# First pair's keys and queries selected from the common projection, and three turns of the mixtures placed anew, in a four-layer kernel on eight cores

## The chip, the cores and the metric

One Trainium2 chip, all eight of its NeuronCores, one launch. Every core computes its own 256 tokens from start to end and no core waits for another. The metric is the device time of the slowest core in microseconds (us). Before the change it is 195.61 us, the median of three runs (195.59 to 195.64).

## What is computed

Two sequences of 1024 tokens with 128 channels go through four residual layers, each on a layer norm of its input:

```
x = x + attn_a(norm(x))     # 16 heads of 8 channels, every token sees all 1024, grouped linear maps
x = x + ffn(norm(x))        # mixture: 8 experts, 128 -> 512 -> 128, the best 2 of 8 weighed per token
x = x + attn_b(norm(x))     # 16 heads, buckets of 64 tokens that see their own and the one before, then an MLP
x = x + ffn(norm(x))        # the same mixture again
```

In `attn_a`, `qkv = grouped_linear(x)`, `softmax(q*scale @ k.T) @ v`, then a grouped projection. In `ffn`, `logits = x @ router.T`, the softmax of the two highest is the combine weight of these two experts and 0 of the others, and `out = sum_e combine[:, e] * (gelu(x @ w1[e].T + b1[e]) @ w2[e].T + b2[e])`. All eight experts are computed for all tokens.

## The kernel before

**Tiling.** A core owns 256 tokens. Through the first attention and the first mixture it also carries 64 tokens of its neighbour (the halo), so these stages work on 320 columns (`TQ`, the tiles `COLS0` of 128, 128 and 64 tokens), and on 256 (`COLS1`) afterwards. Heads are taken two at a time, as eight pairs.

**First attention.** Keys and queries are needed to more than bf16 accuracy but multiplied in bf16: each is split into three bf16 parts (a copy rounds, a matmul with minus the identity, `less`, takes the rounded part off again in PSUM, the rest is copied, and so on), and the parts are laid in six blocks of rows, so that one bf16 product of 50 rows gives the score to about float32. The split is done once for all pairs (`partk`, `partq`; `do_all_k`, `do_all_q`, `do_less_k`, `do_less_q`) and a product with a 0/1 matrix, `selk{p}` or `selq{p}`, picks a pair's rows out of the parts (`do_kstack`, L1213; `do_qstack`, L1225). Only pairs 1 to 3 are picked in this way; pairs 4 to 7 go through DRAM (`kst`, `qst`). Pair 0 has a projection of its own, with the weights' columns repeated in all six blocks (`wk0`, `wq0`) and a subtraction with `lessk`, `lessq` (L1151 to L1179): it is ready before the common one has begun.

For each pair the row maximum of the scores is taken first: `do_max` (L1260) fills two banks with scores, VectorE reduces 1024 columns (L1032), five such columns for pairs 0 and 1; `join_max` (L1006) and two small GpSimd instructions (L726, L728) follow, and the maximum is turned into two rows of the queries by `do_turn` (L1302), copied by ScalarE and VectorE (L843, L1042). Only then can the pair's scores be computed (L1359) and exponentiated (ScalarE, L869), in five units of two. `do_pv` (L1325) multiplies with the values.

**Order.** Nothing is scheduled by a program: each engine runs a list in order. TensorE runs `AHEAD`, then, per pair and unit, the scores and what `SCHEDULE` lists for that unit. VectorE runs the same list's maxima, turns and norms; ScalarE runs exponentials and the copies of what was stacked. Stacks after pair 1 and the values `v` (L1236) all pass through one PSUM bank, `OB`, each waiting until the one before it is copied out (`ob_free`).

**Mixture** (class `Mixture`, L382). `tensor` computes `up(0)`, then `up(e)` and `down(e - 1)` for e = 1 to 8, each as three float32r products per chunk (high and low parts of activations and of weights). Beside it, ScalarE applies GELU (L500), VectorE and ScalarE split the result (L534, L509, L546), VectorE weighs an expert's result with its combine weights (`weigh`, L549 to L555, into `yw`), and GpSimd adds the weighed results of experts 0 to 5 to `acc` (L651). The combine weights are transposed at `COMBINE_AT = (2, 0)`, after the first chunk of `up(2)` (L409 to L413), copied by ScalarE (L517 to L519), and sent through DRAM to all partitions (`sync`, `CB`). `acc` is turned back into token rows within `down(7)` (L442 to L447), experts 6 and 7 after it (L481 to L487):

```
for e in range(ADDED, E):
    pe.wait_ge(S("y_weighed"), e0 + e + 1)
    for t, at, k in self.cols:
        ins = nc.tensor.matmul(sums("nb")(t, k), yw[e % 2][:, at:at + k], ident, start=False, stop=(e == E - 1),
                               skip_group_check=True)
```

The next stage's statistics (L285) or, in the second mixture, the final copies (L971) start on each tile's turned sum.

Of the kernel before, what the change touches and what calls it, by code (L numbers as in the profile page):

```python
# [63 lines left out]
def max_rows(j):  # L64
# [9 lines left out]
FIRST = dict(ident=P, wk0=P, wq0=P, onecol=4)  # L74
SECOND = dict(wq=P, wk=P, wv=P)
LATER = dict(wpa=P, bpa=P, rw=E, b1e=E * FC, colb=12, mask4=4, hm=2,
             wqkvb=3 * P, bvb=P, bob=P, b2b=P, wob=P, w1b=FF, w2b=FC * P)
HALVES = dict(identb=P, less=P, lessk=2 * P, lessq=2 * P, causal=P, tri=E * E)
ON_CHIP = 4
SELECTS = {f"{name}{p}": 3 * P for p in range(1, ON_CHIP) for name in ("selk", "selq")}  # L80
# [10 lines left out]
    first=([("v", 0), ("max", 1, 2)], [("qstack", 2)], [("max", 1, 3), ("kstack", 2, 0), ("max", 1, 4), ("kstack", 2, 1)],  # L91
           [("max", 2, 0), ("kstack", 3, 0)], [("turn", 1), ("max", 2, 1), ("v", 1), ("max", 2, 2)]),
# [24 lines left out]
def extras(p, u):  # L117
# [3 lines left out]
    for kind, *of in SCHEDULE[row][u]:  # L121
# [6 lines left out]
        if kind == "pv":  # L128
# [32 lines left out]
def build(nc, dram, out):  # L161
    with ExitStack() as ctx:
# [19 lines left out]
        ident, wk0, wq0, onecol = (c1[k] for k in FIRST)  # L182
        wq, wk, wv = (c4[k] for k in SECOND)
# [5 lines left out]
        lessk, lessq = (c3[k].rearrange("p (s m) -> p s m", s=2) for k in ("lessk", "lessq"))  # L189
# [23 lines left out]
        with ExitStack() as one:  # L213
# [5 lines left out]
            with ExitStack() as early:  # L219
                partq = sb("partq", [P, 3, TQ], BF16, early)  # L220
                partk = sb("partk", [P, 3, N], BF16, early)
                first_q = sb("first_q", [P, 2, TQ], BF16, early)
                first_k = sb("first_k", [P, 2, N], BF16, early)
# [146 lines left out]
        COMBINE_AT = (2, 0)  # L370
        ADDED = E - 2
        TURN_SUM_AT = (E - 1, 0)

# [8 lines left out]
        class Mixture:  # L382
# [12 lines left out]
            def tensor(self, pe):  # L395
# [19 lines left out]
                def down(e):  # L415

                    if e >= len(YB):
                        pe.wait_ge(S("y_weighed"), e0 + e - len(YB) + 1)
# [8 lines left out]
                    for half in range(2):  # L427
# [53 lines left out]
                for e in range(ADDED, E):  # L481
                    pe.wait_ge(S("y_weighed"), e0 + e + 1)
                    for t, at, k in self.cols:
                        ins = nc.tensor.matmul(sums("nb")(t, k), yw[e % 2][:, at:at + k], ident, start=False, stop=(e == E - 1),  # L484
                                               skip_group_check=True)
                        if e == E - 1:
                            ins.then_inc(self.sem("y_turned"), 1)  # L487
# [1158 lines left out]
```

## Time and profile before

| | |
|---|---|
| median of three runs | 195.61 us |
| the profiled execution: time, span of its slowest core | 195.31 us, 193.5 us (core 3) |
| spans of the eight cores | 190.4 to 193.5 us |
| TensorE busy | 177.4 us, 92% |
| VectorE, ScalarE, GpSimd busy | 138.9, 127.6, 55.9 us (72, 66, 29%) |
| chain that ended last | TensorE 69%, ScalarE 15%, VectorE 8% |

Times of the rows below are microseconds from the start of core 3's span. In a timeline row the first number is the start, the second the duration of the merged pieces (`x6` is six instructions), and the bracket is idle time of that engine before it and who ended it. A row's `L` is the line of the program.

### The profile page before, as it was taken

How to read it: one execution, taken by the hardware profiler on the slowest of the kernel's cores; microseconds unless marked ns; L12 is line 12 of the kernel's file. 1: busy time of each engine (PE TensorE's matmuls, PEld its weight loads, DVE VectorE, ACT ScalarE, POOL GpSimd, SP SyncE). 2: the span in 40 equal slices, each digit the busy share in tenths (PEclk: the TensorE clock that was granted, in tenths of full speed). 3: DMA queues.
4: the chain of work that ended last, by engine and by line, in shares of the span. 5: the costliest groups of instructions: out<-in, count | busy, mean ns of one | idle time of the engine just before them, and what ended most of it. 6: DMA issues, size and time to landing. Idle time of an engine off the chain costs nothing.

```text
span 193.5 us, 4159 instructions; the slowest of 8 cores (190.4 to 193.5 us)
## 1 busy us (share of the span) xinstructions
PE 177.4 (92%) x1582; PEld 111.8 (58%) x1582; DVE 138.9 (72%) x280; ACT 127.6 (66%) x269; POOL 55.9 (29%) x108
## 2 busy tenths in 40 slices
PE   7398988988989999899999999999999889999994
PEld 2152352422322322335497999975877576989993
DVE  1825987878899899316687889964988515867991
ACT  2215777877997987984579578822587562877851
POOL 0400000000048989992110005403240142200440
PEclk9759999999999999999999999999999999999999
DMA  5800122310840333333000620000000000006000
GB/s 111 248 14 0 39 71 60 71 69 18 292 167 0 112 110 112 108 112 108 0 2 6 157 114 5 0 0 0 3 0 3 0 5 0 0 4 217 0 0 27
DMA packets 5134, 11.44 MB, mean 59 GB/s; under 512 B 412, under 2 KB 3316, under 8 KB 4760
## 3 DMA queue, kind: packets, MB, share of 16 engines
q1 hardware_dynamic: 5116, 11.20, 18.5%
q8 instruction: 12, 0.20, 0.4%
q14 instruction: 6, 0.05, 0.1%
HBM read 10.53 MB, written 0.67 MB: 58 GB/s over the span
## 4 chain that ended last, share of the span: by engine, by line
PE 69%; ACT 15%; DVE 8%; issue 2%; DMA 2%; POOL 1%; SPq 0%; DVEq 0%; ACTq 0%
PE ps L424 13%; PE ps L406 12%; PE ps L1334 9%; ACT EX L869 7%; PE ps L1359 4%; DVE mx L1032 4%; PE ps L1289 3%; PE ps L356 3%; PE ps L1426 3%; PE ps L1435 2%; DMA X<-in_x 2%; PE ps L1153 2%; PE ps L1449 1%; PE ps L484 1%; PE ps L1183 1%
## 5 line engine op out<-in xcount | busy, mean ns | idle before, releaser
L1032 DVE TENSOR_REDUCE mx<-ps 128x2 f32<-128x1024 f32 x40 | 47.7, 1222 | 5.3 <-PE ps L1289 3.0
L869 ACT ACTIVATE EX<-ps 128x512 f32<-128x512 f32 x80 | 44.2, 598 | 6.6 <-PE ps L1359 5.4
L500 ACT ACTIVATE G<-ps,later 128x320 f32<-128x320 f32 (+1 forms) x64 | 27.4, 496 | 11.7 <-PE ps L406 11.7
L546 DVE TENSOR_TENSOR GL<-G,GH 128x640 fp32r<-128x640 f32 (+1 forms) x32 | 26.3, 832 | 2.6 <-ACT GH L509 1.1
L1334 PE MATMUL ps<-EX,Vs 128*9 128x320 f32 x256 | 22.6, 434 | 0.4 <-ACT KA L830 0.3
L356 PE MATMUL ps<-warmth 128*128 128x512 bf16 x63 | 19.3, 409 | 2.0 <-DVE warmth L975 1.2
L651 POOL TENSOR_TENSOR acc<-acc,yw 128x320 f32<-128x320 f32 (+1 forms) x12 | 9.9, 822 | 32.7 <-DVE yw L554 31.9
L406 PE MATMUL ps<-XH,WH 128*128 128x320 f32 (+1 forms) x64 | 19.3, 301 | 0.0
L406 PE MATMUL ps<-XH,WL 128*128 128x320 f32 (+1 forms) x64 | 18.9, 296 | 0.0
L406 PE MATMUL ps<-XL,WH 128*128 128x320 f32 (+1 forms) x64 | 18.9, 295 | 0.0
L424 PE MATMUL ps<-GH,WH 128*128 128x320 f32 (+1 forms) x64 | 18.2, 299 | 0.0
L738 POOL TENSOR_TENSOR WL<-WR,WH 128x256 fp32r<-128x256 f32 x24 | 17.5, 731 | 1.9
L424 PE MATMUL ps<-GH,WL 128*128 128x320 f32 (+1 forms) x64 | 17.9, 294 | 0.0
L1359 PE MATMUL ps<-QA,KA 50*128 50x64 bf16 (+1 forms) x256 | 15.7, 232 | 2.1 <-ACT EX L869 1.9
L1359 PEld LDWEIGHTS ps<-QA,KA 50*128 50x128 bf16 x256 | 6.7, 94 | 17.0 <-ACT EX L869 12.9
L351 POOL TENSOR_TENSOR rstd<-rstd,mhalf 128x1 f32<-128x1 f32 (+2 forms) x9 | 7.1, 788 | 31.0 <-DVE rstd L346 31.0
L424 PE MATMUL ps<-GL,WH 128*128 128x320 f32 (+1 forms) x64 | 14.0, 299 | 0.0
L726 POOL CAST mparts<-mf 128x6 bf16<-128x6 f32 (+2 forms) x8 | 1.5, 192 | 42.5 <-DVE mf L1006 42.5
L1289 PE MATMUL ps<-KA,QA 50*128 50x512 bf16 x64 | 12.2, 382 | 1.6 <-DVE mx L1032 0.8
L509 ACT ACTIVATE GH<-G 128x640 fp32r<-128x640 f32 (+1 forms) x18 | 12.3, 686 | 0.6
L424 PEld LDWEIGHTS ps<-GH,WH 128*128 128x128 f32 x64 | 12.1, 189 | 1.0 <-issue 0.5
L406 PEld LDWEIGHTS ps<-XH,WH 128*128 128x128 f32 x64 | 12.1, 189 | 0.1
(207 smaller groups left out, 320.8 us busy)
## 6 DMA issues: line engine op xcount, KB each, us to landing
WR<-in_ffn_w SPq DMA_DIRECT2D x8, 512.0 KB, 3.6
CB<-m_combs SPq DMA_DIRECT2D x1, 1280.0 KB, 7.6
later<-in_later SPq DMA_DIRECT2D x1, 1117.0 KB, 8.1
CB<-m_combs SPq DMA_DIRECT2D x1, 1024.0 KB, 6.2
selects<-in_selects SPq DMA_DIRECT2D x1, 576.0 KB, 7.4
X<-in_x SPq DMA_DIRECT2D x2, 256.0 KB, 4.0
kst<-partk SPq DMA_DIRECT2D x3, 128.0 KB
KA<-kst SPq DMA_DIRECT2D x2, 192.0 KB
```

The source lines that it names most:

```text
L356: nc.tensor.matmul(ps[:, bank, :], warmth[:, 0:P], warmth[:, :], start=True, stop=True)
L406: ins = nc.tensor.matmul(ps[:, UB[f], 0:n], a[:, e, 0, w], x[:, 0:n], start=(k == 0), stop=(k == 2))
L424: return nc.tensor.matmul(y, a[:, e, 1, f * P:(f + 1) * P], g[e % 2][:, f, 0:n], start=(f == 0 and k == 0), stop=(f == FC - 1 and k == 2))
L500: nc.scalar.activation(G[e % 2][:, f, 0:n], ps[:, UB[f], 0:n], ACT.Gelu, bias=b1e[:, e, f:f + 1]).then_inc(S("gelu_out"), 1)
L509: nc.scalar.activation(GH[e % 2][:, f:f + 2, 0:n], G[e % 2][:, f:f + 2, 0:n], ACT.Copy)\
L546: nc.vector.tensor_tensor(GL[e % 2][:, f, 0:n], G[e % 2][:, f, 0:n], GH[e % 2][:, f, 0:n], ALU.subtract)\
L738: nc.gpsimd.tensor_tensor(wl, raw, wh, ALU.subtract).then_inc(S("w_low"), 1)
L869: nc.scalar.activation(to, s, ACT.Exp).then_inc(S("exp_done"), 1)
L1032: nc.vector.tensor_reduce(to, ps[:, bank:bank + 2, :], AX, ALU.max, negate=True).then_inc(S("max_done"), 1)
L1289: nc.tensor.matmul(ps[:, bank + j, :], QA[head_rows(j), p, at:at + P], KA[head_rows(j), p, half], start=True, stop=True).then_inc(S(f"max_ ...
L1334: last = nc.tensor.matmul(ps[32 * h:32 * h + D + 1, OB, 0:TQ], Vs[:, k, 4 * q + h, :], EX[(2 * q + h // 2) % 3][:, k, h % 2, :], start=(k ...
L1359: ins = nc.tensor.matmul(ps[:, SB[(2 * f + j) % 3], i * n:i * n + n], KA[head_rows(j), p, s * P:(s + 1) * P], QA[head_rows(j), p, at:at + ...
```

## The change

It has two parts.

**Start of the first attention.** Pair 0's own projection, its subtraction and their copies are gone (`wk0`, `wq0`, `lessk`, `lessq`, `first_k`, `first_q`). The common projection takes their place and pair 0 is picked from its parts by three selecting products per half and three for the queries, as pairs 1 to 3 are. The first halves of the key parts and the query parts are copied by ScalarE, the second halves by VectorE. The order ahead of the first exponential now includes both stacks of pairs 0 and 1, the first values and one stack of pair 2; the schedule of pair 0 is lighter by these. One warming matmul ahead of the turn falls away for pairs 0 and 1. The selecting matrices come in two transfers, and transfers change order.

**Mixtures.** The combine weights are transposed one chunk later. Expert 6 is turned within the last half of `down(7)`, no longer after it. Expert 7 is weighed tile by tile, each tile turned as it is ready.

```
-AHEAD = [("max", 0, 0), ("max", 0, 1), ("all_k", 1), ("all_q",), ("less_k", 1, 0), ("less_k", 1, 1), ("max", 0, 2),
-         ("less_q", 1), ("less_k", 2, 0), ("less_k", 2, 1), ("max", 0, 3), ("less_q", 2), ("max", 0, 4),
-         ("kstack", 1, 0), ("kstack", 1, 1), ("qstack", 1), ("turn", 0), ("max", 1, 0), ("max", 1, 1)]
+AHEAD = [("less_k", 1, 0), ("less_q", 1), ("less_k", 1, 1), ("less_k", 2, 0), ("less_q", 2), ("less_k", 2, 1),
+         ("kstack", 0, 0), ("qstack", 0), ("kstack", 0, 1), ("max", 0, 0), ("kstack", 1, 0), ("max", 0, 1), ("kstack", 1, 1),
+         ("max", 0, 2), ("qstack", 1), ("max", 0, 3), ("v", 0), ("max", 0, 4), ("kstack", 2, 0), ("turn", 0),
+         ("max", 1, 0), ("max", 1, 1)]
...
-    first=([("v", 0), ("max", 1, 2)], [("qstack", 2)], [("max", 1, 3), ("kstack", 2, 0), ("max", 1, 4), ("kstack", 2, 1)],
-           [("max", 2, 0), ("kstack", 3, 0)], [("turn", 1), ("max", 2, 1), ("v", 1), ("max", 2, 2)]),
+    first=([("max", 1, 2), ("qstack", 2)], [("max", 1, 3), ("kstack", 2, 1)], [("max", 1, 4), ("kstack", 3, 0)],
+           [("max", 2, 0), ("v", 1)], [("turn", 1), ("max", 2, 1), ("max", 2, 2)]),
...
-STACK_BANK = {(1, 0): 0, (1, 1): 1}
-QSTACK_BANK = {1: 2}
+STACK_BANK = {(0, 0): 6, (0, 1): 7, (1, 0): 0, (1, 1): 1}
+QSTACK_BANK = {0: 3, 1: 2}
...
             for stage in range(3):
-                for i in range(2):
-                    c = slice(512 * i, 512 * i + 512)
-                    act.wait_ge(S("k0_ready"), 2 * stage + i + 1)
...
+                act.wait_ge(S("k_ready"), 2 * stage + 1)
+                nc.scalar.activation(partk[:, stage, 0:512], ps[:, 0, :], ACT.Copy).then_inc(S("k_copied0"), 1)
                 act.wait_ge(S("q_ready"), stage + 1)
                 nc.scalar.activation(partq[:, stage, :], ps[:, 2, 0:TQ], ACT.Copy).then_inc(S("q_copied"), 1)
...
             for stage in range(3):
-                to = QA[:, 0, :] if stage == 2 else first_q[:, stage, :]
-                ve.wait_ge(S("q0_ready"), stage + 1)
-                nc.vector.tensor_copy(to, ps[:, 4, 0:TQ]).then_inc(S("q0_copied"), 1)
+                ve.wait_ge(S("k_ready"), 2 * stage + 2)
+                nc.vector.tensor_copy(partk[:, stage, 512:1024], ps[:, 1, :]).then_inc(S("k_copied1"), 1)
...
+            for p in range(2):
+                for i in range(2):
+                    stack_out(p, i)
+            v_out(0)
+            stack_out(2, 0)
             turned(0)
...
-                keep_warm(1, bank + 1)
+                if p >= 2:
+                    keep_warm(1, bank + 1)
...
-        COMBINE_AT = (2, 0)
+        COMBINE_AT = (2, 1)
+        TURN_SEVENTH_AT = (E - 1, 1)
...
+                        if (e, half) == TURN_SEVENTH_AT:
+                            pe.wait_ge(S("y_weighed"), (E - 1) * self.r + ADDED + 1)
+                            for t, at, k in self.cols:
+                                nc.tensor.matmul(sums("nb")(t, k), yw[ADDED % 2][:, at:at + k], ident, start=False, stop=False,
+                                                 skip_group_check=True)
...
-                for e in range(ADDED, E):
...
+                for i, (t, at, k) in enumerate(self.cols):
+                    pe.wait_ge(S("y_last"), len(COLS0) * self.r + i + 1)
+                    nc.tensor.matmul(sums("nb")(t, k), yw[(E - 1) % 2][:, at:at + k], ident, start=False, stop=True,
+                                     skip_group_check=True).then_inc(self.sem("y_turned"), 1)
...
-                weigh(E - 1)
+                for t, at, k in self.cols:
+                    nc.vector.tensor_tensor(yw[(E - 1) % 2][:, at:at + k], ps[:, YB[(E - 1) % len(YB)], at:at + k],
+                                                  CB[:, E - 1, at:at + k], ALU.mult).then_inc(S("y_last"), 1)
...
             sp.dma_start(first[:, :], dram["first"]).then_inc(S("first_in"), 16)
+            sp.dma_start(halves[:, :], dram["halves"]).then_inc(S("halves_in"), 16)
+            soon = 4 * 3 * P
+            sp.dma_start(selects[:, 0:soon], dram["selects"][:, 0:soon]).then_inc(S("selects_soon"), 16)
             sp.dma_start(second[:, :], dram["second"]).then_inc(S("second_in"), 16)
-            sp.dma_start(halves[:, :], dram["halves"]).then_inc(S("halves_in"), 16)
-            sp.dma_start(selects[:, :], dram["selects"]).then_inc(S("selects_in"), 16)
+            sp.dma_start(selects[:, soon:], dram["selects"][:, soon:]).then_inc(S("selects_in"), 16)
```

## Rows read from the trace of the kernel before

**Rows 1.** Spans and mean granted clock of two cores.

```profile
core 3: 193.5 us, clock 0.982
...
core 7: 190.4 us, clock 1.000
```

**Rows 2.** Core 3 by stretch: length, engines' busy time (x), PEclk, DMA share, GB/s.

```profile
7.00:8.00 1.00, 0.22 (x1) 0.22 (x2) 1.00 (x5) 0.24 (x1) 0.76 (x1) 0.76 0.94 291
```

**Rows 3.** Timeline of TensorE, 0 to 32 us.

```profile
7.78 0.69 PE L1140 MATMUL ps<-first,XN 128*128 128x128 f32 x2 [2.41 <-DMA first<-in_first]
...
13.16 1.61 PE L1153 MATMUL ps<-XT,first 128*128 128x512 f32 x2
...
23.23 1.47 PE L1221 MATMUL ps<-partk,selects 128*128 128x512 bf16 x6
24.54 0.57 PE L1232 MATMUL ps<-partq,selects 128*128 128x320 bf16 x3
...
25.44 0.28 PE L1311 MATMUL ps<-halves,mparts 128*2 128x128 bf16 x4
```

**Rows 4.** Timelines of ScalarE and VectorE, 0 to 40 us.

```profile
24.09 1.33 ACT L830 ACTIVATE KA<-ps,first 128x512 bf16<-128x512 f32 x2 [1.08 <-PE ps L1221]
...
27.09 1.09 ACT L869 ACTIVATE EX<-ps 128x512 f32<-128x512 f32 x2 [0.86 <-PE ps L1359]
...
17.83 0.69 DVE L998 CAST partk<-ps 128x512 bf16<-128x512 f32 x1 [0.82 <-PE ps L1183]
18.43 6.20 DVE L1032 TENSOR_REDUCE mx<-ps 128x2 f32<-128x1024 f32 x5
...
25.14 0.49 DVE L1038 CAST QA<-ps 128x320 bf16<-128x320 f32 x1 [0.31 <-PE ps L1232]
```

**Rows 5.** Timelines of VectorE and ScalarE, 26 to 62 us.

```profile
34.44 1.23 DVE L1032 TENSOR_REDUCE mx<-ps 128x2 f32<-128x1024 f32 x1 [0.95 <-PE ps L1289]
...
35.87 0.43 ACT L843 ACTIVATE QA<-ps 2x320 bf16<-2x320 f32 x1
...
37.80 1.08 ACT L869 ACTIVATE EX<-ps 128x512 f32<-128x512 f32 x2
...
44.96 0.43 ACT L843 ACTIVATE QA<-ps 2x320 bf16<-2x320 f32 x1
...
52.21 0.43 ACT L843 ACTIVATE QA<-ps 2x320 bf16<-2x320 f32 x1
```

**Rows 6.** Timeline of all engines, end of the first mixture.

```profile
125.64 0.97 PE L446 MATMUL ps<-first,acc 128*128 128x128 f32 x6
...
126.55 0.56 PE L424 MATMUL ps<-GL,WH 128*128 128x320 f32 x2
...
127.53 0.45 PE L424 MATMUL ps<-GL,WH 128*128 128x320 f32 x2
...
128.03 0.49 DVE L554 TENSOR_TENSOR yw<-ps,CB 128x320 f32<-128x320 f32 x1 [0.81 <-PE ps L424]
...
129.25 0.88 DVE L285 BATCH_NORM_STATS2 st<-ps 128x6 f32<-128x128 f32 x3 [0.73 <-PE ps L484]
```

**Rows 7.** Timeline of all engines, end of the second mixture.

```profile
187.84 0.68 PE L446 MATMUL ps<-first,acc 128*128 128x128 f32 x4
...
188.30 0.50 PE L424 MATMUL ps<-GL,WH 128*128 128x256 f32 x2
...
189.00 0.28 PE L424 MATMUL ps<-GH,WL 128*128 128x256 f32 x1
...
189.24 0.50 PE L424 MATMUL ps<-GL,WH 128*128 128x256 f32 x2
...
189.78 0.42 DVE L554 TENSOR_TENSOR yw<-ps,CB 128x256 f32<-128x256 f32 x1 [0.60 <-PE ps L424]
...
190.78 0.50 ACT L971 ACTIVATE X<-ps 128x128 f32<-128x128 f32 x2 [3.77 <-PE ps L484]
```

**Rows 8.** Waits of TensorE's weight loads, 164.2 to 191 us: total, times, longest.

```profile
PEld ps L412 <- DVE comb L630: 0.3, 1, 0.3
```

More of the change, by code:

```diff
@@ L71 @@
 COLS1 = ((0, 0, P), (1, P, P))
-FIRST = dict(ident=P, wk0=P, wq0=P, onecol=4)
-SECOND = dict(wq=P, wk=P, wv=P)
+FIRST = dict(ident=P, wq=P, wk=P, onecol=4)
+SECOND = dict(wv=P)
 LATER = dict(wpa=P, bpa=P, rw=E, b1e=E * FC, colb=12, mask4=4, hm=2,
              wqkvb=3 * P, bvb=P, bob=P, b2b=P, wob=P, w1b=FF, w2b=FC * P)
-HALVES = dict(identb=P, less=P, lessk=2 * P, lessq=2 * P, causal=P, tri=E * E)
+HALVES = dict(identb=P, less=P, causal=P, tri=E * E)
 ON_CHIP = 4
-SELECTS = {f"{name}{p}": 3 * P for p in range(1, ON_CHIP) for name in ("selk", "selq")}
+SELECTS = {f"{name}{p}": 3 * P for p in range(ON_CHIP) for name in ("selk", "selq")}
 LN1G, LN1B, LN2G, LN2B, BQ, BKC, B1C = 0, 1, 2, 3, 4, 5, 6
@@ L181, in build @@
         second, c4 = packed("second", SECOND, F32)
-        ident, wk0, wq0, onecol = (c1[k] for k in FIRST)
-        wq, wk, wv = (c4[k] for k in SECOND)
+        ident, wq, wk, onecol = (c1[k] for k in FIRST)
+        wv = c4["wv"]
         wpa, bpa, rw, colb, mask4, hm = (c2[k] for k in ("wpa", "bpa", "rw", "colb", "mask4", "hm"))
@@ L847, in values_out @@
                 nc.scalar.activation(OT[:, q, :], ps[:, OB, 0:TQ], ACT.Copy).then_inc(S("o_out"), 1)
-            for i in range(2):
-                stack_out(1, i)
+            for p in range(2):
[3 more added lines that the diff above has]
+            stack_out(2, 0)
             turned(0)
@@ L1244, in _ @@
             do_all_k(0)
+            do_all_q()
+            do_all_k(1)
+            pe.wait_ge(S("halves_in"), 16)
             def slot_free(item):
@@ L1343, in _ @@
             DO = dict(filler=do_filler, kstack=do_kstack, qstack=do_qstack, max=do_max, turn=do_turn, norm=do_norm, pv=do_pv, less_k=do_less_k, less_q=do_less_q,
-                      v=do_v, warm=lambda n: keep_warm(n, MB[slot_of(("turn", PAIRS - 1))] + 1), all_k=do_all_k, all_q=do_all_q)
+                      v=do_v, warm=lambda n: keep_warm(n, MB[slot_of(("turn", PAIRS - 1))] + 1), all_q=do_all_q)
             for item in AHEAD:
@@ L1561, in selector @@
         return full.reshape(P, -1)
-    def taking_off(parts):
-        full = np.zeros((P, 2, P), f32)
-        for r, part in enumerate(parts):
-            for i in range(PAIR_ROWS):
-                row = row_of(i // D, r, i % D)
-                full[row, :part, row] = -1
-        return full.reshape(P, -1)
-    def repeated(w):
-        full = np.zeros((P, P), f32)
-        for r in range(NR):
-            for i in range(PAIR_ROWS):
-                full[:, row_of(i // D, r, i % D)] = w[:, i]
-        return full
     wqkv = blockdiag(a["L0_attn_a_w_qkv"])
@@ L1609 @@
     shared = {
-        "first": pack(FIRST, dict(ident=np.eye(P, dtype=f32), wk0=repeated(wqkv[:, P:2 * P]), wq0=repeated(wqkv[:, 0:P]),
-                                  onecol=onecol), f32),
-        "second": pack(SECOND, dict(wq=wqkv[:, 0:P], wk=wqkv[:, P:2 * P], wv=wqkv[:, 2 * P:]), f32),
+        "first": pack(FIRST, dict(ident=np.eye(P, dtype=f32), wq=wqkv[:, 0:P], wk=wqkv[:, P:2 * P], onecol=onecol), f32),
+        "second": pack(SECOND, dict(wv=wqkv[:, 2 * P:]), f32),
         "halves": pack(HALVES, dict(identb=np.eye(P, dtype=f32), less=-np.eye(P, dtype=f32),
-                                    lessk=taking_off(K_PARTS), lessq=taking_off(Q_PARTS),
                                     causal=causal, tri=rows(np.tril(np.ones((E, E), f32), -1).reshape(-1))), bf16),
-        "selects": pack(SELECTS, {f"{name}{p}": selector(parts, p) for p in range(1, ON_CHIP)
+        "selects": pack(SELECTS, {f"{name}{p}": selector(parts, p) for p in range(ON_CHIP)
                                   for name, parts in (("selk", K_PARTS), ("selq", Q_PARTS))}, bf16),
```

104 lines of the change are left out of this document (26 added, 78 removed).

## The prediction, made before the changed kernel had run

> **What bounds the kernel now.** I read the spans of the cores first, then the start of core 3 engine by engine, then the two places in each mixture that the diff touches. All eight cores do the same work, and the cores differ by what their clock did in the first 15 us: core 7 kept 2.4 GHz and ends at 190.4 us, core 3 fell to 1.2 GHz and ends at 193.5 us [rows 1]. The fall came half way through the slice from 7 to 8 us, whose mean is 0.76 [rows 2], while TensorE rested for 2.41 us between its warming matmuls and the first transpose [rows 3]. The slowest core sets the metric, so I work on core 3.
>
> From 18.43 us the start is VectorE's: five reductions back to back take 6.20 us [rows 4], then join, split and turn (25.44 us, [rows 3]), and the first exponential at 27.09 us [rows 4]. From its turn at 25.44 us pair 0 takes some 10 us to the copy of pair 1's turn at 35.87, pair 1 then 9.1 and pair 2 7.25 [rows 3, 5]. In the mixtures TensorE is the chain: its products follow one another with hardly a gap, and whatever is put between them moves the end.
>
> **The start, step by step.** The projections in float32 keep their place: K first half, Q, K second half, the last ending at 13.16 + 1.61 = 14.77 us [rows 3]. Taken away are pair 0's six copies by ScalarE, three by VectorE and its six subtractions; before, these were all that lay between 14.77 and the first reduction. Now the critical branch is the second half of the keys. A copy by VectorE takes 0.69 us [rows 4], a subtraction, of the size of one selecting matmul, 0.38 (six take 1.47, so one every 0.22 after the first 0.38 [rows 3]). With 0.04 per handover:
> - copy 14.81 to 15.50, subtraction to 15.93, copy to 16.66, subtraction to 17.09, copy to 17.82;
> - by then the first half is stacked (three matmuls, 0.82, from 16.93) and the queries too (0.57 [rows 3], to 18.17); the second half's stack issues right behind, at about 18.0, to 18.81;
> - ScalarE's copy into `KA`, about 0.69 (two take 1.33 [rows 4]), to 19.54; two score matmuls of 0.4, to 19.98; the reduction starts at 20.05.
>
> That is 1.6 us after 18.43. VectorE's copy of pair 1's queries (0.49 [rows 4]) now stands between the third and fourth reduction; before, it ran while GpSimd split the maximum. It adds 0.45. TensorE is never the later one here: between two reductions of 1.24 us it has one stack or the values and the next scores. So turn 0 comes at 25.44 + 1.6 + 0.45 = 27.5 us, 2.05 us late, and the first exponential at 29.15.
>
> What comes back: in pair 0's loop, between that exponential and pair 1's first one (37.80 [rows 5]), ScalarE had the first values, one stack and their waits to serve; these are now ahead of the turn, in ScalarE's idle time, and the long queue through bank `OB` is two items shorter. ScalarE now has ten exponentials of 0.54, four copies and a turn copy (0.45, 0.65, 0.65, 0.60, 0.45: 2.8 us). Without a wait, pair 1 starts at 29.15 + 5.4 + 2.8 = 37.35: so the start can gain 0.45 us at most. If nothing comes back it loses 2.05. I stepped the five units through with these durations: exponentials at 29.2, 30.9, 32.5, 34.4 and 36.3 (each held by the copy before it), turn 1 on TensorE at 36.0 with its copies out at 37.25, pair 1's first exponential at 37.9. That is 0.1 late, and from there the lists are as before. One stretch is unclear: before, VectorE's reduction at 34.44 came 0.95 us after the engine fell idle [rows 5], longer than its scores took; whether such a stall sits on the new path too I price at half of it either way. I take **+0.1** for the start, bounds -0.45 and +2.05.
>
> The transfers are nothing: `first`, the third in the queue, is in by 7.78 us [rows 3], and the two put right behind it, which pair 0 now needs, are used at 14.8 and 16.9 us. The stores of parts to DRAM start earlier, and their loads are needed for pair 4 only. The fallen warming matmul was not on the chain, see below for its other side.
>
> **The mixtures, step by step.** Expert 6's turn used to run behind the last product, under VectorE's weighing of expert 7. Now it stands ahead of the last two low products. In the first mixture the same kind of group, six matmuls at 125.64, holds the next product until 126.55: 0.91 us [rows 6]. The products around 127.53 wait for nothing, so `down(7)` ends at 127.98 + 0.91. Given back: the first tile of 128 columns is weighed in about 0.28 (0.49 for 320, 0.42 for 256 [rows 6, 7], so 0.28 on the same line) instead of 0.49, and its turn no longer queues behind expert 6's: 0.73 us lay between the weighing's end (128.52) and the statistics (129.25), but only 0.58 in the second mixture (190.20 to 190.78), where the queue was empty [rows 6, 7]. So 0.21 + 0.15 = 0.36 back, net **+0.55**. The other two tiles are weighed while the first is turned.
>
> In the second mixture four matmuls cost 188.30 - 187.84 = 0.46 [rows 7]; TensorE stood 0.12 before 189.24, which takes that much up; the shorter weighing gives 0.14. Net **+0.2**. Bounds for both together: -0.5 if the turns cost nothing, +1.4 if nothing is given back.
>
> The combine weights one chunk later: in the second mixture TensorE waited 0.3 for them [rows 8] and now has three products to do meanwhile; in the first it did not wait. Everything behind shifts: **-0.3**, bounds -0.3 and 0. The broadcast lands some 0.35 later; the first weighing has more than that to spare behind it in both mixtures.
>
> **Sum.** 0.1 + 0.55 + 0.2 - 0.3 = +0.55 us. Against the profiled execution (195.31, of which the span is 193.5) that is 195.9; the median of the runs is 0.3 above that execution, so **196.2 us**.
>
> **Rivals.** *The clock falls a second time.* TensorE's list ends at about 25.8 us with pair 2's stack, and turn 0 waits for VectorE until 27.5, without the warming matmul; more gaps follow (28.2, 29.2). Before, core 3 fell during a rest of 2.41 us, when some two thirds of it were over, and none of the rows shows as long a rest again. Against it: the rest is shorter than that one, and dense work lies before it. The one fall costs core 3 3.1 us over core 7 [rows 1]; one half as long, in a stretch with gaps of its own, about 1.1. Time 197.3. It decides if one of the slow cores shows 0.50 between 26 and 33 us. The Trainium skill ("TensorE: Matmul & The Clock Gate", section "A second HAM failure mode: psum-queue depth-cycling") says that short rests between groups of matmuls can be frequent enough to make the clock swing; by that rule this rival is the outcome, and the trace has shown one such fall only at the start.
>
> *The late start does not come back*, since the copies of pair 0 hold each other as before: +1 to +2, 197.0. For it: pair 0's 10 us are far above ScalarE's own work, so waits fill them. Against it: several of these waits were for items that are now done.
>
> *Faster: pair 1 shrinks.* Pair 1 takes 9.1 us, pair 2 7.25 [rows 5]; part of the difference is waits on bank `OB`. If the shorter queue takes 1.2 us out of it, the sum is -0.6 and the time 195.0. It decides once turn 2's copy comes before 44.3 us on core 3. Against it: pair 1's own list is unchanged, and its products with the values need every stack first.
>
> *Nothing to measure:* the start gives 0.3 to 0.5 back and meets the mixtures' loss: 195.6.
>
> **Chances.** My forecast 0.38, of which a sixth falls within 0.2% (0.39 us; this is about what a measurement can tell from no change); the second fall 0.18; the lateness that stays 0.07; nothing 0.16; faster 0.21. Slower is 0.32 + 0.18 + 0.07 = 0.57, same 0.06 + 0.16 = 0.22, faster 0.21. The range, 194.9 to 197.7, takes in the second fall and most of the faster case; the forecast's own is 195.7 to 196.8.
>
> **What would show it.** First reduction near 20.05 us and turn 0 near 27.5 on core 3; pair 1's first exponential near 37.9; turn 2's copy near 45.1; in each mixture the group of expert 6 ahead of the last low products, `down(7)` 0.9 and 0.35 later against `up(7)`; no wait at the combine weights; granted clock 1.00 from 15 us on. I am wrong if the first reduction starts before 19.5, if the clock falls again, or if the last products turn out to wait for VectorE, so that the group fits in.

## The result, and the profile after

The changed kernel takes 200.5 us (median of 10 runs, 199.55 to 201.71), the kernel before 195.62 us on the same chip (10 runs, 194.74 to 195.87). The ratio is 1.0257, 95% interval 1.023 to 1.0284: slower by 4.9 us where 0.6 was forecast, and outside the range.

The profiled execution took 200.0 us. The page of it, on its slowest core (busy time by engine, then tenths in 40 slices):

```profile
span 198.1 us, 4154 instructions; the slowest of 8 cores (193.3 to 198.1 us)
...
PE 179.2 (90%) x1577; PEld 112.1 (57%) x1577; DVE 139.3 (70%) x283; ACT 125.1 (63%) x262; POOL 56.4 (28%) x108
...
PEclk9859995599999999999999999999999999999999
```

TensorE's clock strip has two dips, one in the second and third slice, as before, and a new one in the seventh and eighth, from about 30 to 40 us. The spans of the cores, with their mean granted clock, against [rows 1]:

```profile
core 0: 193.3 us, clock 0.991
...
core 6: 198.1 us, clock 0.957
core 7: 194.5 us, clock 0.974
```

Core 7 kept its clock through the first 20 us again and still has 0.974; only core 0 keeps the 0.991 that four cores had before. The stretches of core 6 show where (length, busy time of the engines, then the granted clock):

```profile
20.00:26.00 6.00, 5.73 (x32) 2.34 (x30) 5.69 (x6) 2.03 (x4) 0.00 (x0) 1.00 0.18 57
26.00:27.00 1.00, 0.00 (x0) 0.00 (x0) 0.66 (x2) 0.63 (x1) 0.20 (x1) 1.00 0.32 66
27.00:28.00 1.00, 0.61 (x8) 0.28 (x8) 0.25 (x1) 0.25 (x1) 0.21 (x1) 1.00 0.22 90
28.00:30.00 2.00, 1.18 (x22) 0.69 (x20) 1.97 (x3) 1.07 (x3) 0.00 (x0) 0.70 0.25 80
30.00:38.00 8.00, 7.82 (x32) 2.17 (x31) 4.38 (x5) 4.58 (x10) 0.40 (x2) 0.50 0.24 73
```

The timeline of TensorE on core 6 there:

```profile
25.09 0.82 PE L1175 MATMUL ps<-partk,selects 128*128 128x512 bf16 x3
27.39 0.28 PE L1267 MATMUL ps<-halves,mparts 128*2 128x128 bf16 x4 [1.48 <-POOL mparts L736]
...
28.39 0.39 PE L1244 MATMUL ps<-KA,QA 50*128 50x512 bf16 x2 [0.37 <-DVE QA L1027]
...
29.56 0.61 PE L1244 MATMUL ps<-KA,QA 50*128 50x512 bf16 x2 [0.45 <-DVE mx L1017]
...
31.98 1.46 PE L1175 MATMUL ps<-partk,selects 128*128 128x512 bf16 x3
```

TensorE has done pair 2's stack and rests 1.48 us for the turn of pair 0, which waits for GpSimd's split of the maximum. Before, two stacks, the queries and a warming matmul ran right up to the turn [rows 3]. Two shorter rests follow, and then the clock is at 0.50, the lower of its two levels: three selecting products of 512 columns take 1.46 us and not 0.82. ScalarE now waits for them. Its copies of the turns of pairs 0, 1 and 2, on core 6 and then on core 0, whose clock stayed up:

```profile
27.75 0.43 ACT L829 ACTIVATE QA<-ps 2x320 bf16<-2x320 f32 x1 [1.12 <-PE ps L1269]
...
36.80 0.69 ACT L816 ACTIVATE KA<-ps,first 128x512 bf16<-128x512 f32 x1 [1.66 <-PE ps L1175]
...
40.66 0.43 ACT L829 ACTIVATE QA<-ps 2x320 bf16<-2x320 f32 x1
...
49.08 0.43 ACT L829 ACTIVATE QA<-ps 2x320 bf16<-2x320 f32 x1
```

```profile
26.59 0.43 ACT L829 ACTIVATE QA<-ps 2x320 bf16<-2x320 f32 x1 [1.12 <-PE ps L1269]
...
35.88 0.43 ACT L829 ACTIVATE QA<-ps 2x320 bf16<-2x320 f32 x1
...
44.26 0.43 ACT L829 ACTIVATE QA<-ps 2x320 bf16<-2x320 f32 x1
```

From the first copy to the third is 17.67 us on core 0 and 21.33 on core 6: with the same instructions, this fall costs 3.66 us. Before, the same stretch took 19.16 on core 3 (25.80 to 44.96, [rows 5]). The granted clock of the stretch (third number from the right), for three of the cores (core 0, 1, 2), shows the sizes that occur:

```profile
24.00:40.00 16.00, 11.87 (x118) 5.14 (x118) 13.34 (x16) 12.02 (x23) 0.80 (x4) 1.00 0.23 66
...
24.00:40.00 16.00, 12.48 (x106) 5.24 (x107) 12.03 (x14) 10.95 (x22) 0.79 (x4) 0.79 0.22 66
...
24.00:40.00 16.00, 13.26 (x84) 5.26 (x84) 10.55 (x13) 8.38 (x16) 0.80 (x4) 0.68 0.20 66
```

One core is at 1.00, two are at 0.79 (6.8 us at half clock by its records), five at 0.68 (10.2 us). The first of the reductions on core 6, behind VectorE's last copies, and the second block of them behind the queries' copy:

```profile
17.23 0.69 DVE L983 CAST partk<-ps 128x512 bf16<-128x512 f32 x1 [0.48 <-PE ps L1146]
18.38 0.49 DVE L1023 CAST QA<-ps 128x320 bf16<-128x320 f32 x1 [0.46 <-PE ps L1186]
20.31 3.49 DVE L1017 TENSOR_REDUCE mx<-ps 128x2 f32<-128x1024 f32 x3 [1.44 <-PE ps L1244]
23.71 0.48 DVE L1023 CAST QA<-ps 128x320 bf16<-128x320 f32 x1
```

The end of the first mixture, on core 0, answers to [rows 6]:

```profile
126.70 0.31 PE L423 MATMUL ps<-GH,WL 128*128 128x320 f32 x1
...
126.85 0.97 PE L450 MATMUL ps<-first,yw 128*128 128x128 f32 x6
127.74 0.56 PE L423 MATMUL ps<-GL,WH 128*128 128x320 f32 x2
128.34 0.62 DVE L579 TENSOR_TENSOR yw<-ps,CB 128x128 f32<-128x128 f32 x3 [1.82 <-PE ps L423]
...
129.22 0.88 DVE L283 BATCH_NORM_STATS2 st<-ps 128x6 f32<-128x128 f32 x3 [0.25 <-PE ps L487]
```

Expert 6's turn (L450) stands between two products and holds the next one for 0.89 us. From the last product's start to the statistics is 1.48 us here and was 1.72 (129.25 - 127.53).

**Where the 4.6 us of span went.** Core 6 after and core 3 before both fell for 6.8 us at the start, so their milestones can be set side by side. Core 3's are in [rows 5, 6, 7] and in the first two lines here, core 6's in the lines on its copies above and in the last three here.

```profile
10.39 1.91 PE L1153 MATMUL ps<-XT,first 128*128 128x512 f32 x2
...
25.80 0.43 ACT L843 ACTIVATE QA<-ps 2x320 bf16<-2x320 f32 x1 [0.38 <-PE ps L1313]
```

```profile
10.16 1.92 PE L1138 MATMUL ps<-XT,first 128*128 128x512 f32 x2
...
134.05 0.88 DVE L283 BATCH_NORM_STATS2 st<-ps 128x6 f32<-128x128 f32 x3 [0.25 <-PE ps L487]
...
195.41 0.50 ACT L960 ACTIVATE X<-ps 128x128 f32<-128x128 f32 x2 [3.87 <-PE ps L487]
```

```
                                        before    after    difference
to the first projection of the keys      10.39    10.16      -0.23
... to ScalarE's copy of turn 0          15.41    17.59      +2.18
... to its copy of turn 2                19.16    21.33      +2.17  (-1.49 as on core 0, +3.66 by the fall)
... to the first statistics              84.29    84.97      +0.68
... to ScalarE's last copy into X        61.53    61.36      -0.17
```

The second fall is 3.66 of 4.63 us. What is left, +0.97, is 0.69 from the start, 0.51 from the mixtures and the last attention, and -0.23 of arrival that is not the change's.

**On the chips of the experiments** many cores were held at 0.81 of the clock, some at 0.50, in the mixtures, in every kernel, the one before too. The medians there tell little of an edit, so kernels are compared by cores of equal mean clock. A mean of 1.00 is a core without a fall, 0.991 goes with 3.4 us at half clock in all, and 0.98 with 6.8 us ([rows 1] has the first and the third). Two executions in which every core took 268 us or more, one of the kernel before (391.58 us, experiments 13 to 15) and one of experiment 1 (315.36 us), are left out of these means. Mean end in us, with the number of cores:

```
                                 1.00        0.991       0.98
before, experiments 1 to 4    190.6 (6)   192.5 (25)  193.7 (13)
before, 5 to 8                190.7 (6)   192.4 (11)  193.9 (7)
before, 9 to 12               190.8 (5)       -       193.9 (5)
before, 13 to 15              190.6 (10)  192.6 (22)  193.7 (8)
changed kernel                191.4 (1)   193.0 (12)  193.5 (10)
```

The changed kernel's row is from twelve executions on the first chip. Of their 96 core spans, 73 lie at lower clocks: 28 at about 0.97 (mean 195.7), 38 at about 0.957 (197.9) and 7 below.

### The profile page after: what moved, and what is told of

The parts are those of the page before. It is cut to its first block, busy times and chain, and to the rows that moved or that the text cites. A ratio compares the mean times of both kernels' runs of the same rounds, so it can differ in the third digit from the quotient of the medians.

```text
span 198.1 us, 4154 instructions; the slowest of 8 cores (193.3 to 198.1 us)
## 1 busy us (share of the span) xinstructions
PE 179.2 (90%) x1577; PEld 112.1 (57%) x1577; DVE 139.3 (70%) x283; ACT 125.1 (63%) x262; POOL 56.4 (28%) x108
## 4 chain that ended last, share of the span: by engine, by line
PE 72%; ACT 12%; DVE 9%; issue 2%; DMA 2%; POOL 1%; SPq 0%; DVEq 0%; ACTq 0%
PE ps L423 13%; PE ps L405 13%; PE ps L1290 9%; ACT EX L858 6%; DVE mx L1017 5%; PE ps L1315 5%; PE ps L1244 3%; PE ps L354 3%; PE ps L1382 3%; PE ps L1391 2%; DMA X<-in_x 2%; PE ps L1175 2%; PE ps L1138 2%; PE ps L1405 1%; PE ps L1466 1%
## 5 line engine op out<-in xcount | busy, mean ns | idle before, releaser
L501 ACT ACTIVATE G<-ps,later 128x320 f32<-128x320 f32 (+1 forms) x64 | 27.5, 498 | 11.4 <-PE ps L405 10.0
L354 PE MATMUL ps<-warmth 128*128 128x512 bf16 x61 | 18.9, 418 | 2.0 <-DVE warmth L964 1.2
L1315 PE MATMUL ps<-QA,KA 50*128 50x64 bf16 (+1 forms) x256 | 16.5, 239 | 2.1 <-ACT EX L858 1.9
L1244 PE MATMUL ps<-KA,QA 50*128 50x512 bf16 x64 | 13.1, 405 | 3.0 <-DVE mx L1017 1.1
```

What stands on the lines that cost most here:

```text
L354: nc.tensor.matmul(ps[:, bank, :], warmth[:, 0:P], warmth[:, :], start=True, stop=True)
L501: nc.scalar.activation(G[e % 2][:, f, 0:n], ps[:, UB[f], 0:n], ACT.Gelu, bias=b1e[:, e, f:f + 1]).then_inc(S("gelu_out"), 1)
L1244: nc.tensor.matmul(ps[:, bank + j, :], QA[head_rows(j), p, at:at + P], KA[head_rows(j), p, half], start=True, stop=True).then_inc(S(f"max_ ...
L1315: ins = nc.tensor.matmul(ps[:, SB[(2 * f + j) % 3], i * n:i * n + n], KA[head_rows(j), p, s * P:(s + 1) * P], QA[head_rows(j), p, at:at + ...
```

## The experiments

**1. The rest filled.** The changed kernel with warming matmuls put back ahead of the turns, six for pair 0.

```
-                if p >= 2:
-                    keep_warm(1, bank + 1)
+                keep_warm(1 if p else 6, bank + 1)
```

> The changed kernel with six warming matmuls ahead of pair 0's turn and one ahead of pair 1's, as a filler of TensorE's rest of 1.5 us. Theory 'clock' (the rest lets the granted clock fall a second time at 27 to 29 us, and that costs 3 to 4 us on the cores it hits): no core shows 0.50 between 25 and 40 us, and the time is that of the changed kernel less 3 to 4 us, 196.2 to 197.3. Theory 'order' (the lists of the start hold each other, and the lower clock is only a companion): the time stays above 199. If only other gaps let the clock fall, it stays at 200 as well, with the fall still to be seen.

Measured: 315.36, 200.49, 198.85 and 197.58 us beside 198.1 for the kernel before (median of 11), on a chip whose second die was held at 0.81 in the mixtures. The first is the profiled execution. Two of its cores ran at 0.56 of the clock and the other six, at full clock, took 312 us and more; it is left out, and the trace shown is that of experiment 5. In the other three, the four cores of the other die end at 192.87 us on average (standard error over runs 0.31), before at 192.59 (0.11), and none of these 12 spans has a mean clock under 0.975. The slowest of the four averages 194.03; with the same start unfilled, in experiment 2, it averages 196.78.

**2. The start alone.** The changed kernel's start with the mixtures of before.

```
-        COMBINE_AT = (2, 1)
+        COMBINE_AT = (2, 0)
...
-        TURN_SEVENTH_AT = (E - 1, 1)
...
```

> The changed kernel's start with the mixtures of before. Theory 'clock': nearly all of the loss of 4.9 us is in the start, 199.8 to 200.3. Theory 'mixtures' (the turn of expert 6 ahead of the low products costs more than its 0.9 us): 198 or below.

Measured: 201.04 us (5 runs). On the undisturbed die the mean end is 194.91 and 14 of 20 cores are under 0.975; the slowest core averages 196.78, before 193.69. In its profile seven of eight cores fall a second time, the eighth has the same rest of 1.48 us and does not. Its few cores at 0.991 end at 192.5 (4), the same as before: without a second fall the new start costs nothing that four spans can show.

**3. The mixtures alone.** The start of before, with the mixtures of the change.

```
-        COMBINE_AT = (2, 0)
+        COMBINE_AT = (2, 1)
...
+        TURN_SEVENTH_AT = (E - 1, 1)
...
```

> The start of before with the changed mixtures (tiles of expert 7 counted on the semaphore of the weighings, as the start of before leaves no other free). By my terms +0.55 + 0.2 - 0.3: 196.1 (195.9 to 196.3). From the core that did not fall a second time (+0.67 in the first mixture, -0.17 from there to the end): 196.1. Rival 'the group fits in': 195.3.

Measured: 198.5 us (6 runs). No second fall. Cores at 0.991 end at 193.18 (13) against 192.50 (25), those at 0.98 at 194.21 (10) against 193.69 (13): the mixtures cost 0.5 to 0.7 us.

**4. A rest alone.** The kernel before, with three clears of an unused buffer on VectorE ahead of the join of pair 0, which make TensorE rest ahead of the turn.

```
...
+                if p == 0:
+                    for _ in range(3):
+                        nc.vector.memset(idle[:, _, :], 0.0)
```

> The kernel before with three idle memsets of VectorE between pair 0's last reduction and the join (about 0.5 us each, 1.5 us in all), so that TensorE rests ahead of turn 0. Nothing else is changed. Theory 'clock, from this rest alone': some cores show 0.50 after 26 us, and the time grows by more than the delay, 198.5 to 201. Theory 'it takes the whole thinner list of pair 0': no fall, and the time grows by at most the delay, 195.6 to 197.2.

Measured: 199.93 us (6 runs). TensorE on core 1 and its clock:

```profile
23.93 0.28 PE L1315 MATMUL ps<-halves,mparts 128*2 128x128 bf16 x4 [1.67 <-POOL mparts L729]
...
25.84 2.08 PE L1245 MATMUL ps<-second,XT 128*128 128x128 f32 x8
```

```profile
24.00:26.00 2.00, 1.63 (x27) 1.10 (x27) 1.68 (x3) 0.52 (x2) 0.00 (x0) 0.76 0.08 29
26.00:28.00 2.00, 2.00 (x10) 1.75 (x12) 1.18 (x2) 0.99 (x2) 0.00 (x0) 0.50 0.21 41
```

The rest is 1.67 us, and three of eight cores fall a second time, all for 3.4 us; on the undisturbed die 10 of 24 spans are under 0.975. So a rest alone brings the fall in the kernel before too, but on fewer cores and for a shorter time. Such a fall costs some 1.5 us from the copy of turn 0 to that of turn 2 (20.38 to 20.43 on cores 1, 2 and 4, 18.89 on the other five).

**5. The rest filled, again,** beside experiment 6.

> The changed kernel with six warming matmuls ahead of pair 0's turn and one ahead of pair 1's, once more, since the first profile of it was of a disturbed execution. Theory 'clock': in the timeline TensorE's rest before turn 0 is under 0.3 us, no core shows 0.50 between 20 and 45 us, turn 0 comes no earlier than in the changed kernel, and pair 1's and pair 2's turns follow as on the changed kernel's one core without a second fall (9.65 and 8.4 us). Time 0.3 to 0.9 over the kernel before. Theory 'order': 2 us or more over it.

Measured: 208.11 us (7 runs) against 205.6 (11) on a chip much of which was held back from 101 us on; so the 208 says little of the change. At full clock 191.3 (7) against 190.7 (6), at 0.991 193.15 (8) against 192.4 (11): +0.6 and +0.75, which is the price of the mixtures (experiment 3) and leaves next to nothing for the start. The trace of the first 100 us is undisturbed. TensorE and its clock on core 3, a core whose first fall was 6.8 us, as on core 6 above:

```profile
25.53 1.46 PE L354 MATMUL ps<-warmth 128*128 128x512 bf16 x6
27.08 0.28 PE L1266 MATMUL ps<-halves,mparts 128*2 128x128 bf16 x4
```

```profile
26.00:28.00 2.00, 1.62 (x13) 0.50 (x11) 0.97 (x4) 0.84 (x2) 0.40 (x2) 1.00 0.28 98
28.00:30.00 2.00, 1.37 (x23) 0.84 (x23) 2.00 (x2) 1.09 (x2) 0.00 (x0) 1.00 0.20 63
```

The clock is at 1.00 from 24 to 40 us on all eight cores, though the two shorter rests behind the turn are still there (0.38 and 0.54 us on core 3). From the copy of turn 0 (27.44) to that of turn 2 (45.20) it takes 17.76 us, as on core 0 of the changed kernel (17.67).

**6. The rest of experiment 4, filled:** the same clears, with eight warming matmuls ahead of pair 0's turn.

```
-                keep_warm(1, bank + 1)
+                keep_warm(1 if p else 8, bank + 1)
```

> The kernel before with the same three idle memsets ahead of the join, and eight warming matmuls, not one, ahead of pair 0's turn, which fill the rest. Theory 'clock': no second fall on any core, and the time is that of the kernel before plus at most the delay of about 0.9 us that the first run with the memsets showed on cores that kept their clock. Rival 'the memsets themselves cost it': as much as with the rest unfilled, 1.8 us over before.

Measured: 211.63 us (4 runs, held back as in 5). The rest is 0.16 us. No core falls a second time, where three of eight did in experiment 4, and every core takes 18.9 us between those two copies. Cores at full clock end at 191.8 (2), at 0.991 at 193.95 (2), 1.1 and 1.55 us later than before: that is the delay by the clears, without a fall. Delay and clock are two separate prices of the same edit.

**7 and 8. Candidates.** Here 20 warming matmuls stand ahead of the first transpose in place of 12, and expert 6 is turned behind the last product, with the combine weights and the tile-by-tile weighing of the change. 7 has the start of before, 8 the changed start with the six matmuls of experiment 1. The lines are those of 8; in 7 the semaphore's counts differ.

```
-            keep_warm(12)
+            keep_warm(20)
...
-                        if (e, half) == TURN_SEVENTH_AT:
-                            pe.wait_ge(S("y_weighed"), (E - 1) * self.r + ADDED + 1)
...
+                pe.wait_ge(S("y_weighed"), (E - 1) * self.r + ADDED + 1)
+                for t, at, k in self.cols:
+                    nc.tensor.matmul(sums("nb")(t, k), yw[ADDED % 2][:, at:at + k], ident, start=False, stop=False,
+                                     skip_group_check=True)
```

> The start of before with 20 warming matmuls, not 12, and mixtures with three edits: combine weights one chunk later, expert 7 weighed and turned by tile, expert 6's turn left behind the last product. Theory 'clock': the first fall (8 us, up to 3.1 us of span) goes away on most cores, -1.5 to -3; the mixtures give 0.36 and 0.14 + 0.3 back, -0.8. In all 2 to 3.5 us under before. Rival 'the first fall is outside the path' or 'the warming matmuls delay the transposes': -0.8 or worse.

> The changed start with 20 warming matmuls and the rest ahead of turn 0 filled with six, and the same mixtures as in the run with the start of before. Theory 'clock': like that run plus the 0.3 us by which the changed start is slower once its clock holds. If the changed start is the faster one at full clock, it is below that run.

Measured: 209.37 us (7 runs) and 210.99 (7) against 205.6. In neither trace does a core fall in the start (the fall that the expectation puts at 8 us is of 3.4 or 6.8), but 56 of 56 and 54 of 56 core spans are under 0.98, with 0.81 and 0.50 in the mixtures. The two others, both of experiment 8, end at 190.4 and 191.0. As a comparison of times this is inconclusive.

**9. The one removed matmul restored.** The changed kernel with one warming matmul ahead of each turn, as before.

```
-                if p >= 2:
-                    keep_warm(1, bank + 1)
+                keep_warm(1, bank + 1)
```

> The changed kernel with the one warming matmul ahead of the turns of pairs 0 and 1 put back, and nothing else. It sits behind pair 2's stack and ahead of the turn, so it covers about 0.2 us of the rest of about 1.5 us. Theory A (the clock falls for the whole of the thin stretch between 25 and 28 us, not for one missing instruction): the second fall stays on more than half of the cores of an undisturbed die, for 6.8 or 10.2 us, slowest core 196 to 198 us, like the changed kernel. Theory B (the removed warming matmul is what made the clock fall): no second fall, slowest core about 194.3 us, like the version with six.

Measured: 206.42 us (6 runs; 212.15 before, most of both held back in the mixtures). The rest is 1.17 us. Four of eight cores fall a second time in its profile (one for 3.4 us, three for 10.2), and of 20 spans that were not held back later, 10 are at 0.965 or less (mean 197.8) and 10 at 0.991 or more. So putting back the removed matmul does not take the falls away, nor make them shorter. Whether it makes them rarer is not shown: 10 of 20 stand beside 14 of 20 in experiment 2 and 73 of 96 in the changed kernel, on other occasions and with other spans left out. Neither theory had this; "more than half" was closer than "none".

**10. Expert 6 turned behind the last product,** in the kernel before, with the combine weights and the tiles of the change (the last lines of experiment 7's diff).

> The kernel before with the combine weights one chunk later and the last weighing cut into tiles of 128 columns, as in the change, but with expert 6's result turned behind the last product, as before. By my sum: combine -0.3, shorter weighing -0.2 in the first mixture and -0.1 in the second, so cores at the same clock end 0.3 to 0.6 us earlier than the kernel before (slowest core about 193.2 against 193.7). Rival: the turns of expert 6 now delay expert 7's first tile, and the early weighing is lost: same as before within 0.2.

**11. Twenty warming matmuls at the start,** in the kernel before (the first lines of experiment 7's diff).

> The kernel before with 20 warming matmuls ahead of the first transpose in place of 12. Theory (TensorE's rest of 2.41 us before the first transpose is what lets the clock fall the first time): no core falls in the first 20 us, and the cores of an undisturbed die end at 190.4 to 191, against 190.4 to 193.7 before: slowest core 2.5 to 3 us earlier. Rival (the fall has another cause, or the longer warming delays the transposes): the same slowest core as before, or later.

**12. Both.**

> The kernel before with the 20 warming matmuls and the mixtures of the version with expert 6's turn behind the last product. If both add up, cores of an undisturbed die end at 190.0 to 190.4 us and the time is about 3 us under the kernel before. Rival: without the first fall the chip holds the mixtures at 0.81 of the clock, as on the chip where this kernel ran first, and the time is 4 us over the kernel before.

Measured: 205.5 us (4 runs), 210.13 (5) and 209.62 (4) against 212.15 (7). These differences are not the edits': in each execution of the kernel before, four to eight cores lie at 0.91 of the clock or less, and in six of the seven one of them at 0.86. Cores of 10 that were not held back: 190.1 (2) at full clock and 193.35 (2) at 0.98, against 190.8 and 193.9, so 0.6 to 0.7 earlier. In 11, TensorE rests 0.33 us on core 0 and at most 0.61 on the others ahead of the first transpose, where it was 2.41 on core 3 [rows 3], and no core falls at the start; the copy of turn 0 comes 13.44 to 13.55 us after the first projection on all eight cores, where before it came at 13.45 on core 7 and 15.41 on core 3. Its best run is 202.83 and the best of before 204.42. But all of its 40 core spans were held back in the mixtures, and all 32 of experiment 12. Core 7 of experiment 11:

```profile
10.00:20.00 10.00, 9.27 (x34) 3.16 (x32) 6.62 (x9) 6.87 (x14) 0.00 (x0) 1.00 0.05 13
...
110.00:190.00 80.00, 78.90 (x625) 65.64 (x624) 50.71 (x116) 47.55 (x107) 18.37 (x25) 0.81 0.05 16
```

**13. Filled behind the turn.** The changed kernel with the six warming matmuls behind pair 0's turn, so that the rest stays.

```
                 last.then_inc(S("turned"), 1)
+                if p == 0:
+                    keep_warm(6, bank + 1)
```

> The changed kernel with six warming matmuls behind pair 0's turn, where the version with warming put them ahead of it. The rest of 1.48 us ahead of the turn stays whole; the thin stretch behind the turn becomes denser. Theory A (the rest alone lets the clock fall): more than half of the cores show the second fall as in the changed kernel, slowest core of a die about 196 to 197 us. Theory B (the rest together with the thin work behind it does): few cores or none fall, and the clock-clean cores end up to 1 us later than in the changed kernel, since the six matmuls hold the scores of pair 1 by at most 1.3 us.

Measured: 201.77 us (9 runs) against 198.15 (11). Core 6, where the clock fell, and core 4, where it didn't:

```profile
25.84 0.37 PE L1267 MATMUL ps<-halves,mparts 128*2 128x128 bf16 x4 [1.48 <-POOL mparts L736]
...
26.20 2.74 PE L354 MATMUL ps<-warmth 128*128 128x512 bf16 x6
```

```profile
27.44 1.47 PE L354 MATMUL ps<-warmth 128*128 128x512 bf16 x6
```

Three of eight cores fall, for 3.4 us each (1.5 us between the copies, 20.4 against 18.94); the others don't. Of the 32 spans on the die that was not held back (one execution aside, in which it was), one lies under 0.98. The answer lies between the theories. The rest alone still makes the clock fall on some cores, as in experiment 4. With dense work behind it the falls are as short as there, where the changed kernel's are of 6.8 and 10.2 us. The six matmuls themselves hold pair 1's scores: 18.94 between the copies against 17.67, so 1.27 us.

**14. Experiment 10 again,** and **15,** the changed kernel with the fill of experiment 1 and expert 6 turned behind the last product.

> The kernel before with the combine weights one chunk later, the last weighing in tiles of 128 columns, and expert 6's turn behind the last product. On the last chip its cores at the full clock ended at 190.0 and 190.2 us against 190.6 to 191.1 for the kernel before. If that holds, cores at equal clock are 0.4 to 0.7 us earlier and the ratio is about 0.997. Rival: that difference was of two cores only, and it is the same within 0.2%.

> The changed kernel with six warming matmuls ahead of pair 0's turn and one ahead of pair 1's, and expert 6's turn put back behind the last product. Sum: changed start +0.3, combine and early weighing -0.5, no second fall: cores at the full clock end at 190.3 to 190.7, the slowest core at 193.3 to 193.8, the same as the kernel before within 0.2%. Rival: the changed start is worth nothing without the second fall (0.0), then 0.5 us faster than before.

Measured: 14 takes 197.67 us (8 runs), 15 takes 198.12 (5), the kernel before 198.15 (11); its first die was held at 0.81 for parts of the mixtures in all three. At equal clock (1.00, 0.991, 0.98):

```
before             190.6 (10)  192.6 (22)  193.7 (8)
experiment 14      190.1 (6)   192.2 (19)  193.3 (7)
experiment 15      190.4 (4)   192.9 (11)  193.6 (5)
```

Experiment 14 is 0.4 to 0.5 us earlier in each column, two to three standard errors in each (a mean has 0.07 to 0.14). It is the only version that comes out ahead of both kernels, by some 0.2%. Experiment 15 is even with the kernel before. The end of the first mixture in 14, on core 4:

```profile
124.37 0.45 PE L425 MATMUL ps<-GL,WH 128*128 128x320 f32 x2
124.66 0.97 PE L484 MATMUL ps<-first,yw 128*128 128x128 f32 x6
125.56 1.07 PE L488 MATMUL ps<-first,yw 128*128 128x128 f32 x6
```

Expert 6's turn (L484) runs while VectorE weighs expert 7; the next product waits for nothing.

## Why the prediction was wrong, point by point

**The step that failed: the second fall of the clock, taken as a rival with a chance of 0.18 and 1.1 us.** The prediction named the place (the end of TensorE's list at about 25.8 us, the rest until turn 0, gaps at 28.2 and 29.2) and the sign to look for (0.50 between 26 and 33 us), and both came: seven of eight cores. Its chance was set too low by the argument that the rest is shorter than the first one and that dense work lies before it. Neither protects: rests of 1.48 (changed kernel), 1.67 (experiment 4) and 1.17 us (experiment 9) all let the clock fall on some cores, in the changed kernel with TensorE 5.73 us busy of the 6 before. Where the rest is filled no trace shows a second fall (experiments 5, 6, 8 and 15). Experiments 4 and 6 differ in this alone, and so do 9 and 5 (one matmul and six ahead of pair 0's turn, one ahead of pair 1's in both); leaving the rest and filling behind it does not take the fall away (13).

The trace of before had this on its other cores, which the prediction did not read. On core 0 the longest rest ahead of the first fall was 1.19 us, half that of core 3, and dense warming work lay before it too:

```profile
6.86 0.46 PE L1140 MATMUL ps<-first,XN 128*128 128x128 f32 x2 [1.19 <-DMA first<-in_first]
...
8.76 1.11 PE L1147 MATMUL ps<-first,XN 128*128 128x128 f32 x4 [0.81 <-DVE XN L295]
```

Its clock fell between 8 and 9 us (0.57 there, 0.50 from 9 to 11), while core 7 rested 1.87 us and kept 1.00. And on core 3 the fall came at about 7.52 us by the 0.76 of [rows 2], 2.15 us into a rest that lasted from 5.37 to 7.78: nine tenths of it were over and not two thirds. By the Trainium skill ("TensorE: Matmul & The Clock Gate", section "A second HAM failure mode: psum-queue depth-cycling") short idle times between groups of matmuls, when they are frequent, can make the clock swing. The trace agrees in that seven cores go to 0.50 behind a rest of 1.48 us and shorter ones. It shows one fall and one return, though, and the frequent short rests are not what decides here: experiment 5 has those of 0.38 and 0.54 us and no fall.

Its price was too low twice. A fall "half as long" as the first, 3.4 us, costs 1.4 to 1.5 (experiments 4, 9, 13), not 1.1. And the falls are of 6.8 us (+1.9 on cores 1 and 3, 19.5 between the copies) or 10.2 us (+3.3 to +3.7 on the other five). The slowest core sets the time, so one long fall among eight cores is enough.

**The start, +0.1.** First reduction at 20.31 and turn 0 at 27.39 on core 6 are close to the 20.05 and 27.5 of the forecast, and turn 0's copy came 2.18 us late relative to the first projection where 2.05 was put. A part of this is luck. The ladder of copies and subtractions held (14.81 to 20.05 forecast, 14.88 to 20.31 measured), but relative to the first projection the first reduction was 2.11 us late and not 1.6. Of the difference, 0.3 is the last projection on core 6, still at the lower clock for longer than on core 3 (1.91 us, not 1.61). And the 0.45 for VectorE's copy between two reductions did not come: from the first reduction to turn 0 it took 7.08 us (20.31 to 27.39), before 7.01 (18.43 to 25.44). The two errors nearly cancel. What comes back between turn 0 and turn 2 is 1.49 us (19.16 to 17.67) where 1.95 was forecast. Without a second fall the start is thus +0.7 on a slow core. On cores at full clock it is less late: 15.14 us from the first projection to the copy (three cores of experiment 15) against 13.45, and +0.3 up to the copy of turn 2. Whole spans show less still (experiment 2, 0.0 on four cores). So this term was put at 0.1 and is 0 to 0.7; which of these, the runs leave open. The rival *late start stays* did not come: most of the lateness did come back.

**The first mixture, +0.55.** Turn of expert 6: 0.91 forecast, 0.89 measured. Given back: 0.36 forecast, 0.24 measured (1.72 to 1.48 us from the last product to the statistics). Net 0.65 by these, 0.68 by the milestones. The step was right and its size 0.1 too low. **The second, +0.2, and the combine weights, -0.3:** together -0.17 where -0.1 stood. Together the mixtures cost 0.5 by the milestones and 0.5 to 0.7 in experiment 3; 0.45 was the sum.

**That the turn fits under the weighing and nowhere else** was in the working, but only as a loss. Experiments 10 and 14 turn it into a gain: with expert 6 behind the last product the other two edits give 0.4 to 0.5 us over the kernel before, and so its new place costs about 1 us in all, on cores of equal clock and from two chips.

**The faster case, pair 1 shrinks by 1.2 us:** pair 1, from turn copy to turn copy, went from 9.09 to 8.38 us on core 0, by 0.7. It is a part of the 1.49 that came back, and too little for that rival.

## What to carry to other kernels

Where a change pulls work forward out of the stretch ahead of a hand-over, look at what TensorE has left to do while it waits: a new rest of one to two microseconds on it can cost more than the microseconds of the rest, since the clock may halve for several times as long on some cores, and the slowest core counts. Read every core of the trace for it and not only the slowest. Price such a rival by the longest fall that could fit, and try it with a few matmuls that do nothing, put into the rest and not behind it. And put small products of TensorE where it waits for another engine anyway; the same six, moved there, changed the sign of the mixtures' edit.

## What the runs showed of the hardware that was not expected

- **The same program, with the same rest, falls on one core and not on another.** In the changed kernel core 0 had its rest of 1.48 us and kept 1.00. Falls in the traces lasted 3.4, 6.8 or 10.2 us, and nothing in between. What decides on which core, and how long, stays open. With dense work behind the rest the falls were fewer and shorter (13); with one matmul in the rest four of eight cores fell, three of them for 10.2 us (9).
- **A third level.** On the chips of the experiments many cores ran at 0.81 in the mixtures, on some for the rest of the program and on others for 12 to 19 us, with up to 20.5 us at 0.50. Where both dies of all kernels were hit (experiments 5 to 12), 34 of the 144 core spans of the kernel before escaped, but only 2 of the 184 of the kernels with 20 warming matmuls (7, 8, 11, 12), in whose traces no core falls at the start. That the missing first fall brings this on fits the counts but was not tested; whether 20 matmuls pay on a chip that isn't held back was not seen either.
